# A graph attention kernel: where its engines load the verdict of a check into a register, and where TensorE sums the check over partitions

### Which function is being tuned?

```python
def reference(x, adj, W, attn):          # x 8192x256, adj 8192x8192
    h = maximum(layernorm(x), 0) @ W     # W 256x256
    s1, s2 = h @ attn[:256, 0], h @ attn[256:, 0]
    e = leaky_relu(s1[:, None] + s2[None, :], 0.2)
    e = where(adj > 0, e, -9e15)
    return x + elu(softmax(e, axis=1) @ h)
```

### What does the change do?

The four engines still load the verdict once each. SyncE does so behind the issue of the last store instead of ahead of its wait for the last block. VectorE does so behind the last block instead of ahead of it, and it makes the verdict between the last two blocks instead of ahead of both. TensorE sums the check over partitions behind the last block's product with W instead of ahead of it. ScalarE's order is as it was.

```diff
--- before.py
+++ after.py
@@ -374,10 +374,9 @@
                     load_x(m // per_group + 1)
 
             for t in range(OWN):
-                if t == OWN - 1:
-                    flag = load_flag(sync)
                 sync.wait_ge(out_ready, t + 1)
                 sync.dma_start(out_dram[t], out_rows[:, t, :]).then_inc(out_stored, 16)
+            flag = load_flag(sync)
 
             def general():
                 for n in range(GROUPS):
@@ -876,13 +875,13 @@
                     if t == OWN - 1:
                         keep_rest(t)
                     finish_rows(t - W_LAG)
+            add_x(OWN - 2)
+            finish_rows(OWN - 2)
             dve.wait_ge(within_summed, 1)
             nc.vector.tensor_scalar(over_any[:, :], ps_within, float(PART), None, ALU.is_lt).then_inc(over_ready, 1)
-            add_x(OWN - 2)
-            finish_rows(OWN - 2)
-            flag = load_flag(dve)
             add_x(OWN - 1)
             finish_rows(OWN - 1)
+            flag = load_flag(dve)
 
             def general():
                 nc.vector.tensor_tensor(shift[:, :], neg_mean[:, :], rstd[:, :], ALU.mult).then_inc(g_shift_ready, 1)
@@ -1055,9 +1054,9 @@
             apply_w(OWN - 2)
 
             pe.wait_ge(out_ready, 2)
+            apply_w(OWN - 1)
             pe.wait_ge(within_ready, 1)
             nc.tensor.matmul(ps_within, ones[:, :], all_within[:, :], start=True, stop=True).then_inc(within_summed, 1)
-            apply_w(OWN - 1)
             flag = load_flag(pe)
 
             def general():
```

### Where does the old version spend its time?

The page is one execution under the profiler, slowest core; times in us unless marked ns, Lnnn a source line. Parts: engine busy times, 40 slices in busy tenths (PEclk is TensorE's granted clock), DMA queues, the critical chain, the costliest instruction groups (busy, mean ns, idle before and its releaser), DMA issues.

```text
span 204.0 us, 4632 instructions; the slowest of 8 cores (202.8 to 204.0 us)
## 1 busy us (share of the span) xinstructions
PE 193.8 (95%) x1686; PEld 170.6 (84%) x1686; DVE 164.2 (81%) x479; ACT 159.8 (78%) x373; POOL 15.2 (7%) x18
## 2 busy tenths in 40 slices
PE   8299999999999999999999999999999999999990
PEld 8289888888888888888888888888888888888880
DVE  0377999999999999999999999998997665015563
ACT  2479999999999999999999999799979000035571
POOL 1030003001100300030030003000300000000000
PEclk9958999999999999999999999999999999999999
DMA  5999999999999979997997898765500000000112
GB/s 47 322 311 328 321 325 349 331 321 345 331 326 292 289 280 313 291 315 259 284 321 241 312 318 268 297 220 206 209 0 0 5 0 3 0 0 29 51 51 77
DMA packets 7653, 43.80 MB, mean 215 GB/s; under 512 B 848, under 2 KB 1872, under 8 KB 2640
## 3 DMA queue, kind: packets, MB, share of 16 engines
q1 hardware_dynamic: 7632, 43.52, 65.9%
HBM read 42.47 MB, written 1.05 MB: 213 GB/s over the span
## 4 chain that ended last, share of the span: by engine, by line
PE 91%; DMA 4%; DVE 1%; SPq 1%; ACT 0%; issue 0%; DVEq 0%
PE acc L991 28%; PE acc L988 28%; PE acc L989 28%; DMA score_sb<-w_columns_attn 4%; PE acc L952 3%; PE acc L960 2%; PE acc L1016 1%; SPq L362 1%; DVE out_rows_sb L840 1%; PE acc L1025 1%; PE acc L1032 1%; PE acc L1028 1%; PE acc L970 0%; DVE x_plus L834 0%; DVEq L295 0%
## 5 line engine op out<-in xcount | busy, mean ns | idle before, releaser
L991 PE MATMUL acc<-arena 128*128 128x257 f16 x512 | 139.5, 275 | 0.0
L989 PE MATMUL acc<-arena 128*128 128x257 f16 x512 | 139.0, 272 | 0.0
L988 PE MATMUL acc<-arena 128*128 128x257 f16 x512 | 138.7, 272 | 0.0
L715 DVE SCALAR_TENSOR_TENSOR arena<-r_bc,u_word,arena 128x1024 f32<-128x1024 f32 (+1 forms) x65 | 82.1, 1263 | 7.5 <-PE acc L991 7.4
L426 ACT ACTIVATE arena<-arena 128x1024 bf16<-128x1024 int32 x64 | 66.6, 1042 | 0.0
L989 PEld LDWEIGHTS acc<-arena 128*128 128x128 f16 x512 | 49.6, 97 | 7.6
L988 PEld LDWEIGHTS acc<-arena 128*128 128x128 f16 x512 | 50.4, 99 | 6.4 <-DVE arena L715 0.2
L991 PEld LDWEIGHTS acc<-arena 128*128 128x128 f16 x512 | 49.7, 97 | 6.5
L475 ACT ACTIVATE arena<-arena,value_scale 128x256 f16<-128x256 f32 x64 | 30.2, 494 | 0.1
L703 DVE SCALAR_TENSOR_TENSOR arena<-arena,value_scale 128x256 f16<-128x256 f32 x64 | 29.7, 474 | 0.0
L655 DVE SCALAR_TENSOR_TENSOR dot_out<-arena,wa_bc 128x256 bf16<-128x256 f32 x72 | 27.0, 416 | 2.0 <-ACT wa_bc L480 1.4
(11 more groups left out here) (70 smaller groups left out, 98.5 us busy)
## 6 DMA issues: line engine op xcount, KB each, us to landing
arena<-adj_columns SPq DMA_DIRECT2D x32, 1024.0 KB, 8.4
arena<-x_nodes SPq DMA_DIRECT2D x7, 1024.0 KB, 11.3
x_own<-x_nodes SPq DMA_DIRECT2D x4, 256.0 KB, 7.2
out_rows<-out_rows_sb SPq DMA_DIRECT2D x8, 128.0 KB, 1.7
score_sb<-w_columns_attn SPq DMA_DIRECT2D x1, 258.0 KB, 7.8
w_sb<-w_rows SPq DMA_DIRECT2D x1, 256.0 KB, 13.3
```

Source lines behind the costliest of these rows:

```text
L715: nc.vector.scalar_tensor_tensor(out=word[:, j % WORD_RING, rows], in0=r_bc[:, rows], scalar=u_word[:, j:j + 1], in1=mask[:, j % MASK_RING ...
L988: nc.tensor.matmul(sums, high, value_high, start=(j == 0), stop=False)
L989: last = nc.tensor.matmul(sums, rest, value_high, start=False, stop=False)
L991: last = nc.tensor.matmul(sums, high, value_rest, start=False, stop=(j == TILES - 1))
```

### How long did it take before?

| | |
|---|---|
| time, median of 3 executions | 205.53 us (205.46 to 205.70) |
| the profiled execution's own time | 205.82 us |
| its span on the slowest core (core 2) | 204.0 us |
| spans of all 8 cores | 202.8 to 204.0 us |
| TensorE busy | 193.8 us, 95% of the span |
| VectorE busy | 164.2 us, 81% |
| ScalarE busy | 159.8 us, 78% |
| the eight stores of 128 KB, issue to landing | 1.7 us (median) |

### What did the forecast say?

The prediction took the end to be set by VectorE's last block, SyncE's store issue, its landing and the engines' stop. It summed 205.53 - 0.74 + 0.05 = about 204.8 us, range 204.5 to 205.3 us.

### Did it help?

About level: a run takes 0.46% less time than it did.

| | before | after |
|---|---|---|
| time, median | 205.70 us (5 executions, 205.46 to 205.98) | 204.68 us (5 executions, 204.62 to 204.80) |
| ratio | | 0.9954 (95% interval 0.9942 to 0.9966) |
| span of the slowest core, in the profiled execution | 204.0 us (core 2) | 203.0 us (core 0) |
| idle time of VectorE ahead of the last block | 0.57 to 0.74 us | 0 |
| SyncE's wait for the last store | 1.4 to 1.6 us | 0.6 to 0.8 us |

The kernel is faster by 0.46%, about 0.95 us; the interval is 0.7 to 1.2 us. (The quotient of the two medians alone is 0.9950, well inside that interval.)

A forecast was written before the change was run, and what follows sets the result against it.

The forecast's parts named there:

- The load is on the chain that ends last: Between VectorE's last two blocks: the verdict's register load leaves it idle 0.74 us, which the change takes off the final chain.
- The comparison's new place: On VectorE, the verdict's 0.15 us comparison moves from ahead of block 6 to between blocks 6 and 7: net 0 to 0.1 us.
- SyncE's and VectorE's loads fit under the last store's landing: After the last store's issue: SyncE's 0.47 us and VectorE's 0.79 us loads fit under SyncE's 1.4 us wait.
- The slow way: At the end, loads follow the last store's landing serially, adding 0.47 + 0.79 us: about 206.1 us; chance of slower 0.04.
- The sum, 0.7 us: Whole kernel: 205.53 - 0.74 + 0.05 = about 204.8 us, with the last block done 0.7 us earlier.
- the low start: The time of the kernel before from which the forecast's sum started, 205.53 us.

### Why was the prediction right?

The main cause of the outcome is VectorE's register load ahead of the last block of rows. It kept VectorE idle for 0.57 to 0.74 us, depending on the core, though all that the block needed was there. With VectorE's load moved behind the last block and SyncE's behind the last store, and nothing else changed, the kernel took 204.79 us, 0.9954 of the 205.78 us before, the same ratio as with the whole change.

The chain that ended last in the kernel before, on the slowest core, goes through the load between the last two blocks (start us, us, what; DVEq L295 is the load and its register steps on VectorE's sequencer):

```profile
199.25 0.43 DVE out_rows_sb L840
199.67 0.38 DVEq L295
200.05 0.03 issue
200.09 0.21 DVEq L295
200.30 0.04 issue
200.33 0.03 DVEq L295
200.36 0.05 issue
200.41 0.43 DVE x_plus L834
```

- **The load is on the chain that ends last, and its removal brings the last block forward by 0.74 us.** Right. The prediction called the idle time the load itself; only 0.38 us of its 0.74 us are the load, the rest are the register steps behind it and short gaps, and all of it goes away with the load. From the start of the last block's `mean_rest` (the operation of VectorE that feeds that block's product with W) to its finished row were 3.27 to 3.28 us before on the four cores with the long gap, and 2.45 to 2.47 us on all eight after: 0.83 us less on the slowest cores. On the four with the short gap it was 0.65 to 0.68 us less, and the mean of the eight is 0.74 us. That is somewhat more than the gap on each core, and the surplus, about 0.08 us, is overlap: without the load between them, the `x_plus` operation of the last block starts about 0.08 us before the last operation of the block ahead of it ends (at 199.31 against 198.97 + 0.42 = 199.39 us where only the loads were moved).
- **The comparison's new place costs 0 to 0.1 us net.** It cost nothing that shows: with the loads moved, it was 2.45 us from `mean_rest` to the last row with the comparison in either place. The sum over partitions was off the path, too: TensorE had ended it at 198.71 us (198.43 + 0.28), and VectorE's comparison started at 199.18 us. Moved by themselves, the sum and the comparison gave no gain (ratio 1.0007, 0.9994 to 1.0021) and lengthened the gap to 0.94 us, as VectorE's load then follows the comparison at once and nothing of it is hidden under the block ahead.
- **SyncE's and VectorE's loads fit under the last store's landing.** Right: SyncE's wait for the landing shrank from 1.4 us or more to 0.6 to 0.8 us, and the time from the last row to the end stayed at 2.7 us in the mean. The slow way, in which the loads get through only behind the landing, did not happen: on the slowest core the last steps of the loads began at 200.8 us on VectorE and 201.3 us on SyncE, both ahead of the branch at 202.1 us.
- **The sum, 0.7 us, came out below the measured 0.95 us** (0.7 to 1.2 us). In the profiled executions the spans of the eight cores fell by 0.91 us in the mean: 0.74 us of that lies between the start of `mean_rest` and the last row, nothing behind it, and about 0.2 us ahead of `mean_rest`, where the order of work is the same before and after. That start, 197.32 us before and 197.14 us after in the mean of the cores, lay between 197.14 and 197.57 us in all six kernels, so 0.2 us there can be scatter; no run shows a cause for it.
- **That 204.8 us came so close to 204.68 us is in part luck.** The forecast started from 205.53 us, the median of three executions, where five gave 205.70 and 31 others 205.78 us; the low start and the small sum nearly cancel. (The sum of 0.69 us is 0.34% of the time, not 0.35%.)
- **What the prediction left out:** it gave SyncE's load no price ahead of the last store. Alone, moving it is worth nothing (ratio 0.9992, 0.9980 to 1.0005), because ahead of the last store SyncE waits for VectorE anyway. But as soon as VectorE is faster, SyncE's load is in the way: with VectorE's load moved alone, the last store left 0.42 us behind its row on the slowest core, and the kernel gained only about 0.56 us (ratio 0.9973, 0.9962 to 0.9983). With both moved, the store follows its row at once, and the way from the last row to the end is 2.67 instead of 3.08 us in the mean: there SyncE's move is worth 0.4 us, where alone it is worth nothing.

The Trainium skill, "Perfetto Trace Analysis", section "Sequencer Loop", says that a sequencer pushes engine instructions into a queue and starts control instructions itself. This case's trace agrees, as the load of 792 ns is a row of VectorE's sequencer and not of the engine. The trace also shows what the load holds up: until its last register step was through at 200.36 us, what stood behind it in the program did not start, though its inputs were there.

The Trainium skill, "Perfetto Trace Analysis", section "DMA Instruction — HWDGE (DVE, Sync)", says that the profiled window of such an instruction ends before the data has moved. The trace agrees: the issue of the last store took 0.33 us, and the stores landed 1.7 us after their issue before the change and 2.0 us after it (medians on the slowest core). The loads use just that time.

### What carries over to other kernels?

Look in the last microseconds for control work (a register load, a check, a branch's preparation) that an engine does between two pieces of output, and put it behind the engine's last useful instruction, under the wait for the last store. Do so on every engine of the chain at once: a step that is hidden behind a slower engine costs nothing now and takes back part of the gain when that engine gets faster. When the profile gives only "issue" as what ended an engine's idle time, look at the rows of its sequencer; here the chain that ended last named them (DVEq L295).

### What did the runs show of the hardware?

- A register load from a one-element verdict is not small beside an operation on a block of rows: with its register steps it held VectorE up for 0.94 us when it followed the comparison at once, more than the two operations of 0.42 us that make a block's rows.
- On SyncE the load took 456 to 473 ns in all six kernels. On VectorE it took 541 to 547 ns where it followed the comparison at once and nothing else ran there, and 544 to 792 ns where it began while an operation of the blocks was running. What sets its length in the second case, no run here shows.
- In the kernel before, VectorE's load took 786 to 792 ns on the cores with even numbers and 621 to 631 ns on those with odd ones, and the gap ahead of the last block was 0.73 to 0.74 us and 0.57 to 0.58 us there. Why the cores differ, no run here shows.
